# A macaron attention block: key parts between the first stagings, an earlier row of maxima, and idle products beside the near maxima and in the tail

**Profiler page.** The page is one execution under the profiler, slowest core; times in us unless marked ns, Lnnn a source line. Parts: engine busy times, 40 slices in busy tenths (PEclk is TensorE's granted clock), DMA queues, the critical chain, the costliest instruction groups (busy, mean ns, idle before and its releaser), DMA issues.

```text
span 495.2 us, 12655 instructions
## 1 busy us (share of the span) xinstructions
PE 458.2 (93%) x4584; PEld 228.5 (46%) x4584; DVE 422.0 (85%) x1115; ACT 393.6 (79%) x743; POOL 192.2 (39%) x427
## 2 busy tenths in 40 slices
PE   1999889869999999999999999999999999999785
PEld 1444433325445454555554554545545454444342
DVE  4857276779899999999999999999999899837975
ACT  1767546329899999999999999999999778799243
POOL 6710055183546344363643446354344613110010
PEclk9999997558999999999999999999999999999989
DMA  4004699969998897989889798888979630000002
GB/s 135 1 0 161 159 328 291 353 225 320 338 312 243 243 306 246 298 263 314 255 237 327 234 302 264 296 255 240 350 225 318 210 106 3 3 3 1 1 0 85
DMA packets 82069, 102.15 MB, mean 206 GB/s; under 512 B 4884, under 2 KB 77916, under 8 KB 82008
## 3 DMA queue, kind: packets, MB, share of 16 engines
q1 hardware_dynamic: 81088, 100.46, 65.0%
q10 hardware_dynamic: 920, 0.90, 0.7%
HBM read 61.52 MB, written 39.44 MB: 204 GB/s over the span
## 4 chain that ended last, share of the span: by engine, by line
PE 76%; DVE 7%; ACT 7%; DMA 5%; issue 3%; POOL 2%; ACTq 0%; DVEq 0%; SPq 0%; POOLq 0%
PE ps L1355 23%; PE ps L1341 14%; PE ps L1332 10%; PE ps L1315 10%; PE ps L1291 5%; PE ps L1184 4%; DMA q<-q_rows 4%; ACT qe_stage L786 3%; PE ps L1372 2%; PE ps L1160 1%; DVE norms L932 1%; DVE bias L951 1%; DMA bias<-in_x 1%; DVE score_copy L1059 1%; ACT bias L786 1%
## 5 line engine op out<-in xcount | busy, mean ns | idle before, releaser
L851 ACT ACTIVATE probs<-ps 128x512 f32<-128x512 f32 x512 | 267.1, 619 | 12.7 <-PE ps L1341 11.4
L1315 PE MATMUL ps<-k,q 48*128 48x512 bf16 (+3 forms) x704 | 181.7, 334 | 5.9 <-DVE near_max L1059 5.4
L1059 DVE CUSTOM_DVE_ANT_0 score_copy<-ps,bias 128x512 bf16<-128x512 f32 x256 | 166.5, 688 | 16.6 <-PE ps L1315 9.8
L1062 DVE TENSOR_REDUCE far_max<-ps 128x1 f32<-128x512 f32 x256 | 166.0, 683 | 5.6 <-PE ps L1315 5.6
L1355 PE MATMUL ps<-probs,v_all 128*32 128x512 f32 x1024 | 136.4, 605 | 1.5 <-ACT probs L851 1.5
L1341 PE MATMUL ps<-q,k 51*128 51x512 bf16 (+3 forms) x704 | 132.1, 322 | 1.2 <-ACT qe_stage L844 1.2
L1332 PEld LDWEIGHTS ps<-ident,bias 64*128 64x128 f32 x1408 | 105.0, 140 | 14.3 <-ACT probs L851 7.2
L1332 PE MATMUL ps<-ident,bias 64*128 64x64 f32 x1408 | 111.5, 227 | 0.1
L844 ACT COPY qe_stage<-ps 128x512 f32<-128x512 f32 x128 | 75.2, 592 | 36.7 <-PE ps L1291 28.4
L1315 PEld LDWEIGHTS ps<-k,q 48*128 48x128 bf16 x704 | 55.7, 95 | 37.1 <-DVE near_max L1059 13.8
L674 POOL TENSOR_SCALAR_AFFINE_SELECT bias<-bias 128x384 f32<-128x384 f32 (+1 forms) x64 | 37.0, 578 | 66.4 <-DMA bias<-qe_dram 66.3
(11 more groups left out here) (105 smaller groups left out, 356.6 us busy)
## 6 DMA issues: line engine op xcount, KB each, us to landing
bias<-qe_dram SPq DMA_DIRECT2D x64, 768.0 KB, 7.4
qe_dram<-qe_stage SPq DMA_DIRECT2D x64, 512.0 KB, 8.9
q<-q_rows SPq DMA_DIRECT2D x30, 192.0 KB, 8.0
k<-k_rows SPq DMA_DIRECT2D x28, 102.0 KB
bias<-in_x SPq DMA_DIRECT2D x2, 512.0 KB, 5.9
out<-bias SPq DMA_DIRECT2D x4, 256.0 KB, 2.5
q_rows<-bias SPq DMA_DIRECT2D x1, 768.0 KB, 3.6
q_rows<-late_rows SPq DMA_DIRECT2D x1, 768.0 KB, 12.6
```

Of the source, the lines that this page charges most:

```text
L851: act.activation(probs[:, 4 * (n % 2) + t, :], ps[:, from_bank, :], ACT.Exp).then_inc(t_freed, 1)
L1059: dve.tensor_tensor_reduce(score_copy[:, t, :], ps[:, from_bank, :], bias[:, s, h, qt, :], 1.0, -3.0e38, ALU.add, ALU.max, near_max[:, par ...
L1062: dve.tensor_reduce(far_max[:, par, tile:tile + 1], ps[:, from_bank, :], AX_X, ALU.max).then_inc(s_freed, 1)
L1315: yield pe.matmul(out, q_set[rows, s, h, P * qt:P * qt + P], keys, start=True, stop=True)
```

**Timings so far.**

- time, median of 3 runs: 497.98 us (496.94 to 509.12)
- profiled execution: 496.96 us, span 495.2 us
- mean granted TensorE clock: 0.960
- busy: PE, DVE, ACT, POOL: 458.2, 422.0, 393.6, 192.2 us
- PE busy from 130 to 460 us: 326.70 of 330 us
- PE busy from 0 to 130 us, by stretches of the windows: 105.71 us

**Computes.**

```python
x = x + 0.5 * ffn(layernorm(x))
x = x + attention(layernorm(x))
x = x + 0.5 * ffn(layernorm(x))

# ffn, M = 64, INNER = 16
s = x @ Win + bin_
h = relu(s[..., None] * W1 + b1)
g = einsum('btmh,mh->btm', h, W2) + b2
out = g @ Wout + bout

# attention
scores = einsum('bhqd,bhkd->bhqk', q * (1/hd)**0.5, k)
R = E[clip(pos_k - pos_q, -127, 127) + 127]
scores = scores + einsum('bhqd,kqd->bhqk', q, R)
out = softmax(scores) @ v @ Wo.T
```

**Modification.** Six things change. ScalarE takes the relus of the second feed-forward layer between the query parts and puts off four of the six key parts until between the first four stagings of qe. TensorE's order follows: `widen(1)` comes after two qe tiles, where it stood behind four, and `out_bias(1)` is split; banks are chosen anew. GpSimd does the first two fixes of unit 1 before it keeps the last columns of unit 2. The row of maxima of unit 0 is turned at the start of slot -3, where it stood after the first tile. Idle products of 128x128 (`spin`) are taken away or made fewer before slot -11, and added beside the last far maxima and in slots -11 to -4. Two more groups of them stand in the tail, before and after `transposes(5)`.

```diff
-ACT_GOES = (0, 8, 11, 14)
+ACT_GOES = (0, 8, 9, 10, 14)
+SPIN_BANK = 7
     # parted_in
-    if t == 2 and n + 3 == 0:
+    if t == 0 and n + 3 == 0:
         return 0
-        Q_BANKS, K_BANKS, V_BANK = ((2, 3), (4, 1)), ((0, 1), (2, 4)), (2, 1)
+        Q_BANKS, K_BANKS, V_BANK = ((2, 3), (4, 1)), ((1, 5), (2, 4)), (2, 1)
-        FFN_OUT = ((0, 1), (4, 1), (4, 6), (7, 3))
+        FFN_OUT = ((0, 1), (4, 6), (4, 6), (7, 3))
     # GpSimd
-            for quarter in range(4):
+            fix(1, 0)
+            for quarter in range(2):
+                keep_last(2, quarter)
+            fix(1, 1)
+            for quarter in range(2, 4):
                 keep_last(2, quarter)
             max_rests(0)
-            for quarter in range(4):
+            for quarter in range(2, 4):
                 fix(1, quarter)
     # ScalarE
             for i in range(3):
                 part_of_q(0, i, 0)
                 part_of_q(0, i, 1)
-            relus_of_go(1)
+                relus_of_go(i + 1)
             act.wait_ge(e_loaded, 48)
             part_of_k(0, 0, 0)
+            load_q(act, 0)
             part_of_k(0, 0, 1)
-            load_q(act, 0)
-            for i in (1, 2):
-                part_of_k(0, i, 0)
-                part_of_k(0, i, 1)
-            relus_of_go(2)
...
             for j in range(8):
                 stage_qe(j)
+                if j < 4:
+                    part_of_k(0, 1 + j // 2, j % 2)
     # TensorE, in each slot
+                if n < -7 and t < 2:
+                    spin(3, idle[1])
+                elif n < -3 and t < 2:
+                    pe.wait_ge(k_parts, 12)
+                    spin(3, K_BANKS[1][0])
     # TensorE, before slot -11
             transposes(2)
-            spin(16)
+            out_bias(1, [0])
             project_q(0)
             rest_of_q(0, 0, 0)
             rest_of_q(0, 0, 1)
             project_k(0, [0])
+            hidden_sum(1, range(PE_GOES[1], PE_GOES[2]))
             rest_of_q(0, 1, 0)
+            rest_of_q(0, 1, 1)
             project_k(0, [1])
-            rest_of_q(0, 1, 1)
+            hidden_sum(1, range(PE_GOES[2], PE_GOES[3]))
             project_v(0)
-            hidden_sum(1, range(PE_GOES[1], PE_GOES[2]))
-            for i in range(2):
-                rest_of_k(0, i, 0)
-                rest_of_k(0, i, 1)
-            hidden_sum(1, range(PE_GOES[2], PE_GOES[3]))
+            hidden_sum(1, range(PE_GOES[3], PE_GOES[4]))
+            out_bias(1, [1])
+            rest_of_k(0, 0, 0)
+            rest_of_k(0, 0, 1)
...
-            out_bias(1)
-            spin(24)
...
-            for j in range(4):
+            qe(0)
+            qe(1)
+            widen(1)
+            rest_of_k(0, 1, 0)
+            rest_of_k(0, 1, 1)
+            for j in range(2, 8):
                 qe(j)
-            widen(1)
-            for j in range(4, 8):
-                qe(j)
-                spin(6)
-            spin(24)
+                spin(4)
+            spin(16)
             transposes(3)
...
             for i in range(13, 16):
                 far(i)
+                spin(4, idle[1])
     # TensorE, tail
             out_bias(3)
+            spin(16, FFN_S[3])
             transposes(5)
+            spin(12, FFN_S[3])
             bottleneck(3)
```

More of the change, by code:

```diff
@@ L1185, in hidden_sum, with out_bias @@
                               start=(j == 0), stop=(j == PE_UNITS[r] - 1)).then_inc(h_used, 1)
-            def out_bias(r):
+            def out_bias(r, some=range(2)):
                 pe.wait_ge(bout_loaded, 16)
-                for bank in FFN_OUT[r]:
-                    pe.matmul(ps[:, bank, :].rearrange("p (t d) -> p t d", d=D), ident[:],
+                for c in some:
+                    pe.matmul(ps[:, FFN_OUT[r][c], :].rearrange("p (t d) -> p t d", d=D), ident[:],
                               bout[:].rearrange("p (o d) -> p o d", o=1).broadcast_to([P, 4, D]),
@@ L1257, in _, with spin @@
             widen(0)
-            def spin(count):
+            def spin(count, bank=SPIN_BANK):
                 pe.wait_ge(ident16_ready, 1)
                 for i in range(count):
-                    pe.matmul(ps[:, S_BANKS[0], P * (i % 4):P * (i % 4) + P], ident16[:], ident16[:], start=True, stop=True)
+                    pe.matmul(ps[:, bank, P * (i % 4):P * (i % 4) + P], ident16[:], ident16[:], start=True, stop=True)
             hidden_sum(1, range(PE_GOES[1]))
             transposes(2)
-            spin(16)
+            out_bias(1, [0])
             project_q(0)
@@ L1459, in _ @@
             pe.wait_ge(q_parts, 6)
-            pe.wait_ge(k_parts, 6)
-            out_bias(1)
             pe.wait_ge(e_ready, 3)
-            spin(24)
             def far(i):
@@ L1509, in _ @@
             rest_of_k(1, 1, 1)
+            idle = T_AT["qe", Q_FIRST - 2]
+            pe.wait_ge(t_freed, idle[0] + 1)
             for i in range(13, 16):
                 far(i)
+                spin(4, idle[1])
             pe.wait_ge(v_ready, QT)
```

**After the run.** Slower: a run takes 2.3% more time than it did.

| | before | changed |
|---|---|---|
| time, median of 4 executions each | 499.24 us | 510.17 us |
| ratio | | 1.023 (95% interval 1.019 to 1.027) |
| profiled execution, span | 495.2 us | 510.4 us |
| mean granted TensorE clock of the profiled one | 0.960 | 0.928 |

The account below looks back on a forecast made before the run. TensorE, busy 99% from 130 to 460 us, was taken as untouched, leaving only the time before slot 0 and the last 30 us. Three terms there and the tail sum to 8 to 9 us off 498: 489.5 us, range 483.5 to 496.

Parts of the forecast that it names:

- its least likely case: Before slot 0: later keys hold up far maxima and qe stores, clock falls earlier; about 499 us; slower by over 2%: 0.03.
- The relus no longer stand behind key parts: 2 to 3 us: Before slot 0: hidden sums and output bias come earlier, worth up to 5 us; keys some 6 us later, so 2 to 3.
- Fixes and row of maxima: 3.5 us: Near maxima of unit 1, before slot 0: two early fixes and the row turned first remove about 3.5 us of waits.
- The idle products hold the clock: 1.5 us: From 80 us through slot 0: holding the clock, at 0.50 before, would give 3 us; 1.5 us counted.
- The tail: 1 us: From 476 us: the 0.59 clock stretches transposes and bottleneck by 1.5 to 2 us together; a gain of 1 us counted.
- The way to a slower kernel that the forecast named: Before slot 0: later keys and an earlier clock fall eat the first two terms, about 499 us; slower by over 2%: 0.03.

**Why the prediction was wrong.**

**What made the kernel 11 us slower.** Nearly all of it lies before the first slot of exponents: in the profiled executions the first product with the values comes 14.7 us later (129.05 us where it was 114.35), and from there to the end the difference is 0.5 us. The largest part, 8.1 us, is TensorE at half clock between the first far and the first near maximum. There follow 5.4 us of idle products in that stretch and beside the near maxima, and 4.3 us before the first far maximum, where TensorE stood 4.83 us for the load of the late keys; 3.1 us were gained behind the row maxima. Three steps of the forecast failed: that only 2 to 3 us of an earlier feed-forward layer would be left of up to 5 when the keys come later (4.3 us were lost), that idle products would hold the clock and cost nothing (they cost 5.4 us and didn't hold it), and that outside its least likely case the clock would be no worse than before (8.1 us).

**The clock is the largest term, and it's only partly the change's.** In the far stage, from the first far to the first near maximum, the clock was at half throughout in the changed kernel (it fell at 68.6 us), and from 79.9 us on in the profiled execution of the kernel before. The stage took 15.8 us before and 23.9 us in the changed kernel freed of its idle products there; its products take 14.65 and 23.43 us. But the kernel before has a mean granted clock of 0.921 to 0.935 over the whole execution in 24 of 49 executions too, and then takes 510.0 us, the same as the changed kernel in nine of its ten (510.1 us, at 0.928 to 0.934). At such a clock the change costs nothing in the median. What it costs at a higher one is known less well. The kernel before takes 499.0 us in its 25 executions at 0.944 and more; the changed kernel has one, 503.4 us at 0.943, and the kernel before took 501.8 to 503.1 us at 0.944 to 0.947. With more idle products in front the changed kernel took 503.9 us in five executions at 0.950 to 0.955, where the kernel before takes 499.9. So the change costs between 1 and 4 us at the higher clock and nothing at the lower one, and it is found at the lower one nine times in ten. A split as uneven as 9 of 10 against 24 of 49 comes about by chance once in thirty times. The slowdown of the medians is mainly this second thing. The Trainium skill, page "TensorE: Matmul & The Clock Gate", section "The HAM clock gate", says that the monitor behind the gate runs freely and so catches the same kernel in different phases from run to run. The two groups of times of one kernel agree with that (499.0 and 510.0 us), though no run here shows the monitor itself.

**What brings the clock down more often** is not settled. Two things were taken away or put in ahead of the far maxima, and both are candidates.

The first is the wait for the keys. In all seven profiles with the changed order TensorE stands for the key load, for 2.4 to 4.8 us, and the fall of the clock that lasts through the far stage comes within that wait or at most 0.4 us from it (63.3 to 68.9 us). The three profiles of the kernel before and its variants have no such wait, and there the fall that lasts comes at 79.9 to 85.4 us. The earlier fall of the changed kernel, at 58 us, was made good again at 65. But all seven are of executions at the lower clock, and no run takes the wait away, so this is seen together and not shown as the cause.

The second is the idle products in front. With 60 put in, the changed kernel had five executions in ten at the higher clock, and its profile kept the upper level until 68 us; the kernel before with 48 of its 88 taken out had none of four there. All four had 0.937 to 0.941, which none of the 49 executions of the kernel before has, so the pattern of the clock did change. But with 60 put in and the keys moved forward as well, none of four was at the higher clock. How often each kernel is at the higher clock stays uncertain: each of these splits comes about by chance more than once in ten times.

Open is also what an execution of the kernel before at the lower clock does, since none was profiled. An estimate from the figures at hand: a mean clock of 0.93 over 508 us means 71 us at half clock, 0.960 over 495 us means 40. The far stage, run wholly at half clock, would hold 20 of these 31 us, so the rest lies elsewhere. At the price of that stage, 8.1 us for 19.7 us more at half clock, the 31 us would cost 13, where 11 were measured. Why the costs told below are outweighed at the lower clock and not at the higher is not known.

**"The relus no longer stand behind key parts: 2 to 3 us."** The beginning was right, and the price of the late keys was the step that failed. The hidden sums began 2.6 us earlier and the moments of the second batch were ready at 58.7 us instead of 63.6. The forecast saw the keys come later and looked only at the DMA engines and at TensorE. It missed that GpSimd, which works in order, waits for the stored keys before it clears `bias`, and only then raises the variances to the power that VectorE needs: VectorE waited 5.07 us for that, and began to normalise at 63.8 us instead of 64.3: all but 0.6 us of the gain was gone. Then TensorE stood 4.83 us for the key load itself, which took 9.4 us from issue to landing. The stage came out at +4.3 us instead of -2.5; up to 2 us of that can be spread, as the same code reached the first far maximum at 72.5, 72.0 and 70.4 us in three executions, against 68.3 and 69.2 us in two with the order of before. With the key parts put back in front of the stagings the kernel took 505.2 us instead of 510.1 at the lower clock. VectorE then waited 0.70 us, and the first far maximum came at 67.7 us, but TensorE still waited 4.4 us for the load, which was issued 3 us later than before.

**"Fixes and row of maxima: 3.5 us."** Right in the stage: 3.1 us in the changed kernel and 3.1 us with these two moves alone in the kernel before. In the time of that kernel only 1.3 to 1.5 us remained, by the medians at the higher and at the lower clock.

**"The idle products hold the clock: 1.5 us."** Wrong in sign. They didn't hold it: it had been at half for 26 us when the first of them came (68.6 and 94.6 us), and it stayed there through all 60. At half clock each costs: four of them 0.54 us in the chain, where 24 took 1.34 us at the upper level before. VectorE could no longer hide them; it waited up to 2.06 us for scores where the kernel before waited at most 1.26. Without the 60 idle products in the slots the stage of the near maxima was back at 13.2 us from 17.2, and the kernel at 506.1 us instead of 510.1. The forecast had counted idle products as free and only asked whether there were enough.

**"The tail: 1 us."** From the transposes of the last layer norm to the end the changed kernel needs 21.5 us instead of 22.6, as forecast. The row had been misread in part: the transposes before (472.6 to 474.8 us) stood ahead of the fall at 476, and what was stretched was the bottleneck (1.80 us for 1.08) and the 16 products behind it (2.59 for 1.71). But the clock dipped earlier in the tail instead, at 481.5 us, 5 us behind the last product with the values where it had been 14. There 16 output products took 3.25 us for 2.02 and the output bias 4.06 for 3.60; first before, then changed:

```profile
466.31 2.02 PE L1383 MATMUL ps<-w_row,at_t 128*128 128x128 f32 x16 [1.24 <-DVE at_t L1139]
```

```profile
481.02 3.25 PE L1394 MATMUL ps<-w_row,at_t 128*128 128x128 f32 x16 [1.24 <-DVE at_t L1143]
```

The 16 idle products in front of the transposes stand in the chain too, for 0.89 us. The sum is +0.5 us.

**The way to a slower kernel that the forecast named** was the right one (late keys, and a clock that falls earlier), but it was priced at 499 us and given 3 chances in 100. Only the loss of two gains was counted in it. A clock that falls 11 us earlier, before the far stage and not near its end, was not multiplied by the products that lie there; that alone came to 8.1 us.

**What to carry to other kernels.**

When work is put off, follow its semaphore to every engine that waits for it, also those that wait only to reuse its room: behind such a wait an engine that works in order keeps unrelated work. Price idle products at half clock, since that is where they run when they fail to hold the clock, and put them only where the engine really waits. Before keys or other loads are put off, ask also whether TensorE will stand idle for them, since in all seven profiles with such a wait the lasting fall of the clock came with it. And take more than a few executions of both kernels, sorted by their mean granted clock, before a difference of 2% is put down to the edit.

**What the runs showed of the hardware.**

The mean granted clock of one and the same kernel on one core falls in two groups, with a gap: 0.944 to 0.963 and 0.921 to 0.935 over 49 executions, with times of 496.8 to 503.1 and 507.5 to 513.1 us and none between. Other orders of nearly the same work have executions in that gap: the kernel before with fewer idle products took 505.4 to 505.8 us at 0.937 to 0.941. A profile of one execution is a profile of one group.

In all ten profiles here the last fall of the clock ahead of slot 0 came at 63 to 85 us, and it stayed at half until slot 0 was under way (until 114 us in the earliest, 133 in the latest), although TensorE was shown busy 4.00 of 4 us in 11 of the 14 windows from 72 to 128 us in the changed kernel. Earlier falls were made good: in the changed kernel it was at half from 58.3 to 65 us, while TensorE was busy 3.86 of 4 us, came back while the transposes of the second batch ran (64.2 to 65.8 us), and was lost again at 68.6 us while TensorE did nothing (67.1 to 71.9 us).
